# Six middle batches of a fused attention and feed-forward kernel, written out instead of looped over

## The diff under test

On each of the five engines the loop over two rounds of three batches is replaced by six calls with a constant batch number.

```diff
@@ block.tensor
             batch(0, 0, "first")
-            with pe.Fori(1, B - ROUND, ROUND) as b:
-                for n in range(ROUND):
-                    batch(b + n, (1 + n) % ROUND, "middle")
+            for b in range(1, B - 1):
+                batch(b, b % ROUND, "middle")
             batch(B - 1, (B - 1) % ROUND, "last")
@@ block.scalar
-            with act.Fori(1, B - ROUND, ROUND) as b:
-                for n in range(ROUND):
-                    batch(b + n, (1 + n) % ROUND, "middle")
+            for b in range(1, B - 1):
+                batch(b, b % ROUND, "middle")
@@ block.vector
-            with dve.Fori(1, B - ROUND, ROUND) as b:
-                for n in range(ROUND):
-                    batch(b + n, (1 + n) % ROUND, "middle")
+            for b in range(1, B - 1):
+                batch(b, b % ROUND, "middle")
@@ block.gpsimd
-            with pool.Fori(1, B - ROUND, ROUND) as b:
-                for n in range(ROUND):
-                    batch(b + n, (1 + n) % ROUND, "middle")
+            for b in range(1, B - 1):
+                batch(b, b % ROUND, "middle")
@@ block.sync
-            with sp.Fori(1, B - ROUND, ROUND) as b:
-                for n in range(ROUND):
-                    batch(b + n, (1 + n) % ROUND, "middle")
+            for b in range(1, B - 1):
+                batch(b, b % ROUND, "middle")
```

## The computation

```python
xn = (x - mean(x)) / sqrt(var(x) + 1e-5)              # x: (8, 512, 128)
q, k, v = split_heads(xn @ Wq), split_heads(xn @ Wk), split_heads(xn @ Wv)
v_r = einsum('bhnd,sd->bhns', v, rope)                # rope: (512, 8)
scores = softmax(einsum('bhnd,bhmd->bhnm', q, k) / sqrt(8))
out = einsum('bhnm,bhms->bhns', scores, v_r)
out = einsum('bhnt,ts->bhns', out, rope)
attn = merge_heads(out) @ Wo + bo
h1 = einsum('gmh,goh->gmo', xg, W1) + b1[:, None, :]  # xg: xn as 8 groups of 512 tokens
ffn = einsum('gmo,gho->gmh', h1, W2) + b2[:, None, :]
return x + attn + ffn
```

## The kernel as it stood

| | |
|---|---|
| median of 3 runs | 472.31 us (471.82 to 472.55) |
| the profiled execution: span | 470.3 us |
| TensorE matmul busy | 437.6 us (93%), 2464 instructions |
| VectorE busy | 360.9 us (77%), 666 instructions |
| ScalarE busy | 326.8 us (69%), 671 instructions |
| GpSimd busy | 128.7 us (27%), 234 instructions |
| instructions in all | 8997 |
| chain that ended last | TensorE 83%, VectorE 9%, "issue" 4%, ScalarE 3%, DMA 1% |
| queues that carry instructions (q8, q14) | 24 packets, 0.39 MB; 28 packets, 0.23 MB |

### One profiled run, no edit

How to read it: one execution, slowest core, us unless ns; L and a number is a source line. 1 busy time by engine, 2 the same in 40 slices (tenths; PEclk the granted TensorE clock), 3 DMA queues, 4 the chain that set the end, 5 groups by cost and what they waited for, 6 DMA issues and landing times.

```text
span 470.3 us, 8997 instructions
## 1 busy us (share of the span) xinstructions
PE 437.6 (93%) x2464; PEld 168.0 (36%) x2507; DVE 360.9 (77%) x666; ACT 326.8 (69%) x671; POOL 128.7 (27%) x234
## 2 busy tenths in 40 slices
PE   5578999999999999999994999999999999999996
PEld 3343333334333333334331333433433343422322
DVE  4799989977888788877883668887788878888602
ACT  4304876786768867787773687778777886778783
POOL 5225721253023421163020341206211351200010
PEclk8769999999999999999998799999999999999999
DMA  5677441255324553346234054243622554230101
GB/s 177 189 225 188 180 128 48 64 158 174 85 84 109 208 135 85 83 146 186 83 81 107 31 184 129 83 126 120 184 73 75 141 196 112 81 81 7 29 24 47
DMA packets 54052, 54.62 MB, mean 116 GB/s; under 512 B 7136, under 2 KB 46464, under 8 KB 54000
## 3 DMA queue, kind: packets, MB, share of 16 engines
q1 hardware_dynamic: 54000, 54.00, 39.7%
HBM read 30.33 MB, written 23.27 MB: 114 GB/s over the span
## 4 chain that ended last, share of the span: by engine, by line
PE 83%; DVE 9%; issue 4%; ACT 3%; DMA 1%; POOL 0%; DVEq 0%; ACTq 0%; POOLq 0%
PE ps_u L297 25%; PE ps_m L281 23%; PE ps_e L287 22%; DVE negmax L659 4%; PE ps_side L239 4%; PE ps_side L236 3%; ACT probs L535 2%; PE ps_side L253 1%; PE ps_side L227 1%; DVE stats L638 1%; DVE xn L759 1%; DVE xn L651 1%; PE ps_m L306 1%; DMA x_all<-in_x 1%; PE ps_m L236 0%
## 5 line engine op out<-in xcount | busy, mean ns | idle before, releaser
L659 DVE TENSOR_REDUCE negmax<-ps_m 128x1 f32<-128x512 f32 x512 | 317.4, 682 | 69.2 <-PE ps_m L281 69.1
L535 ACT ACTIVATE probs<-ps_e 128x512 f32<-128x512 f32 x512 | 270.6, 602 | 69.4 <-PE ps_e L287 54.4
L281 PE MATMUL ps_m<-k_stack,q_stack 96*128 96x512 bf16 x512 | 197.1, 387 | 17.2 <-DMA k_stack<-k_scratch 5.9
L287 PE MATMUL ps_e<-q_stack,k_stack 128*128 128x512 bf16 x469 | 178.0, 383 | 4.1 <-issue 2.5
L297 PE MATMUL ps_u<-probs,v_ones 128*32 128x512 f32 x992 | 133.6, 611 | 0.1
L287 PEld LDWEIGHTS ps_e<-q_stack,k_stack 128*128 128x128 bf16 x512 | 49.3, 98 | 163.6 <-ACT probs L535 86.5
L281 PEld LDWEIGHTS ps_m<-k_stack,q_stack 96*128 96x128 bf16 x512 | 50.2, 98 | 62.1 <-DVE negmax L659 25.5
L824 POOL TENSOR_TENSOR max_parts<-negmax,zero 128x16 bf16<-128x16 f32 x32 | 7.0, 220 | 195.5 <-DVE negmax L659 195.5
L531 ACT ACTIVATE u_sb<-ps_u 128x512 f32<-128x512 f32 x31 | 18.5, 597 | 26.0 <-PE ps_u L297 26.0
L297 PEld LDWEIGHTS ps_u<-probs,v_ones 128*32 128x32 f32 x992 | 19.6, 108 | 43.6 <-issue 29.5
L813 POOL TENSOR_TENSOR parts<-qk_f,parts 128x512 bf16<-128x512 f32 x14 | 16.2, 1154 | 27.7 <-ACT parts L506 27.7
(11 more groups left out here) (110 smaller groups left out, 269.9 us busy)
## 6 DMA issues: line engine op xcount, KB each, us to landing
q_stack<-q_scratch SPq DMA_DIRECT2D x32, 288.0 KB
k_stack<-k_scratch SPq DMA_DIRECT2D x32, 288.0 KB
q_scratch<-parts SPq DMA_DIRECT2D x21, 384.0 KB, 3.5
k_scratch<-parts SPq DMA_DIRECT2D x21, 384.0 KB, 3.0
w_sb<-in_w SPq DMA_DIRECT2D x16, 256.0 KB, 5.0
u_scratch<-u_sb SPq DMA_DIRECT2D x112, 18.0 KB
heads<-u_scratch SPq DMA_DIRECT2D x7, 256.0 KB, 4.4
rden_all<-r_scratch SPq DMA_DIRECT2D x7, 256.0 KB, 3.2
```

Of the source, the lines that this page charges most:

```text
L281: nc.tensor.matmul(ps_m[:, tile_bank(r, tile), :], q_stack[0:MAX_ROW, g, i, c * P:(c + 1) * P], k_stack[0:MAX_ROW, g, i, :], start=True, s ...
L287: nc.tensor.matmul(ps_e[:, tile_bank(r, tile), :], k_stack[:, g, i, c * P:(c + 1) * P], q_stack[:, g, i, :], start=True, stop=True).then_i ...
L535: nc.scalar.activation(probs[:, s % 2, i, c, :], ps_e[:, tile_bank(r, tile), :], ACT.Exp, scale=float(HD) ** -0.5).then_inc(e_done, 1)
L659: nc.vector.tensor_reduce(negmax[:, g % 2, C * i + c:C * i + c + 1], ps_m[:, tile_bank(r, tile), :], AX_X, ALU.max, negate=True).then_inc( ...
```

## Timing with the edit

Change in run time: -2.5%.

The changed kernel takes 460.77 us (median of 4 runs, 460.16 to 461.29), the kernel before, beside it, 472.43 us (471.82 to 473.99). The ratio is 0.9753 with a 95% interval from 0.9728 to 0.9778: 11.7 us less, between 10.5 and 12.9 us by the interval.

A forecast was written before the change was run, and what follows sets the result against it. The prediction took TensorE to bound the kernel where the change acts, one batch per TensorE-bound period. Its sum was 472.3 - 10.7 = 461.6 us, with a range of 460.6 to 463.2 us.

The forecast's parts named there:

- A period can be compared with its neighbours: Middle batches, at the loop's jump back: the period of 63.14 us exceeds the normal 52.44 us by 10.7 us, all saved.
- the stretch at the lower clock: TensorE around the jump back: granted clock averages 0.83 and 0.66 of full speed; counted inside the 10.7 us.
- the first of VectorE's two waits: VectorE before the first normalisation of batch 4: idle 4.20 us, with nothing in the profile that it waits for.
- Batches 4 to 6 run straight on: Second round written out: expected to run without the gap, as batches 1 to 3 already do in a straight line.
- The feared case: Batches 4 to 6: longer straight program fetched too late, a stall in each, 493.7 us; slower by over 0.2% given 0.02.
- The step that was mis-sized: Register arithmetic that disappears elsewhere than at the jump: lies beside a full TensorE and counts nothing.
- The reason given: At the jump back: instructions behind it are likely not at hand and have to be fetched; no separate size.

## Afterwards

### Why the prediction was right

**The main cause.** The loop was long, three batches on each engine, and ran twice. At its one jump back engines had to wait for the code of batch 4. VectorE waited longest, 4.20 us before the first normalisation of that code and 3.41 us after it. TensorE waited 2.51 and 1.66 us for its own code and then 3.71 us for a bank that VectorE had not freed, and its granted clock averaged 0.83 and 0.66 of full speed in the two stretches of 10 us that hold these waits. ScalarE's own wait, 2.77 us, shows when VectorE and TensorE run without the loop; none was seen on GpSimd and SyncE. The batch in which this happened took 63.14 us where the others take 52.44 us. Written out it takes 52.34 us, and the kernel went from 472.43 to 460.77 us. That it is the wait for code was shown by keeping the loop and its jump and adding only a branch prefetch hint at the head of each body: the kernel took 462.0 us, the period 52.62 us, and the first instruction behind VectorE's jump came 0.3 us after it, where it had been 4.6 us. That VectorE's wait by itself is enough for the whole loss was shown by putting the loop back on that engine alone: 471.0 us, with a period of 63.22 us; on TensorE alone it was 465.43 us and 56.61 us.

**A period can be compared with its neighbours.** The forecast took the price from the distance between two of VectorE's output additions, one in each batch: 63.14 - 52.44 = 10.7 us. That includes the stretch at the lower clock without a model of it. That held: the measured gain in that period is 10.80 us. It also made up for an incomplete picture, since the forecast named only the first of VectorE's two waits. Adding up the idle time alone would have fallen short, since TensorE was busy only 6.06 us less in the 20 us around the jump; the other 4.7 us are work at a granted clock of 0.83 and 0.66.

**Batches 4 to 6 run straight on.** The forecast argued that the first round was already straight code without a gap, so the second would be so too. It is: 52.34 to 52.35 us for each period, and VectorE has no idle time at the start of batch 4. The feared case, straight code fetched too late, with a stall in each of the three batches and 493.7 us, did not come.

**The step that was mis-sized.** The forecast put the register arithmetic that goes away at nothing, because it lies beside a full TensorE. It counted 0.1 us a batch. With the batch number kept in a register but no jump, the ordinary period is 52.44 us, and with constants 52.34 to 52.35 us; over the four ordinary periods of the loop that is 0.38 us. That TensorE is full was no reason for this, since its own program held such instructions between the matmuls: with the loop on TensorE alone the ordinary period is 52.39 to 52.40 us, about half of the cost. The other half comes with the loop on ScalarE, GpSimd and SyncE (52.38 to 52.40 us), and none with it on VectorE (52.34 to 52.35 us). The 0.38 us are about half of the 0.83 us between the forecast of 461.6 us and the measured 460.77 us; the rest is smaller than the spread of the runs.

**The reason given was a guess, and the guess held.** The forecast called it likely that the instructions behind the jump had to be fetched. The rows ahead of the change show only an engine that waits for nothing known; they don't say that code is fetched. The runs fit it: 4.29 and 3.82 us of VectorE's standing at the long jump with the loop on it alone, with one and two packets of q14 in the two gaps, none at a jump over one instruction (period 52.35 us), none in straight code. At what distance of a jump the wait begins, no run here shows. The run with the hints shows one thing more: the same long jump can be taken with hardly a wait (462.0 us; 0.3 us on VectorE, and no packet of q14 beside it).

### What to carry to other kernels

Where one period of a loop is longer than its like, look at the first instruction after the jump back on every engine: idle time put down to "issue" on several engines at once is the sign (here 4.20 us on VectorE and 2.51 us on TensorE), and its price is the long period less a normal one, the clock included. With a long loop body and few rounds, write the rounds out, or, where that isn't wanted, put a branch prefetch hint at the head of the body (`hint_back_edge=True`, ten instructions here): that alone brought 471.72 us down to 462.0 us. Doing it on the busiest engine isn't enough: with four engines written out, TensorE among them, and only VectorE's loop left, the kernel still took 471.0 us. How long a body must be for this to matter was not measured.

### What the runs showed of the hardware

- The wait for code behind a long jump came in two parts on VectorE (4.29 and 3.82 us, one normalisation between them) and on TensorE (2.48 and 1.65 us); ScalarE showed one of 2.77 us. Why they differ was not tested.
- Such waits on several engines don't add up: with the loop on VectorE alone the period at the jump was 10.9 us too long, on TensorE alone 4.2 us, on ScalarE, GpSimd and SyncE 2.2 us, and on all five 10.7 us.
- A branch prefetch hint at the head of the loop body left 0.18 us of the 10.7 us, and the first instruction behind VectorE's jump back came 0.3 us after it instead of 4.6 us.
- The profile's queue q8 carries TensorE's instructions and q14 those of VectorE, as the packets show: with the loop on TensorE alone 24 and 16, on VectorE alone 20 and 23, on neither 20 and 16. With it on ScalarE, GpSimd and SyncE they are 20 and 21, so that q14 carries instructions of these too.
- Counts and addresses worked out from a register made an ordinary period 0.1 us longer (52.44 against 52.34 to 52.35 us).
- After TensorE had stood for 8.26 us (loop on VectorE alone), its granted clock averaged 0.67 in the next window of 10 us, though it was busy for 8.89 of them, and 1.00 in the one after; by finer windows it was 0.50 from 253.4 to 263.6 us. Work that ran at the lower clock cost 2.9 us there: the 10.87 us of the longer period less the 7.94 us in which TensorE was busy less.
